# Three LayerNorm steps moved from VectorE to GpSimd, and four squares made one

### What is the reference?

```python
x = x + _layernorm(mixer(_layernorm(x)))        # stage one
x = x + _layernorm(ffn(_layernorm(x)))          # stage two
# mixer, x being the normalised input
xx = jnp.pad(x, ((0, 0), (1, 0), (0, 0)))[:, :-1]
xk = x * time_mix_k + xx * (1.0 - time_mix_k)   # xv, xr alike
# xk, xv, xr -> three 1024x1024 products -> a scan over time -> a product
# ffn
h = jnp.einsum('btd,hd->bth', x, absmean(W_fc))   # 1024 -> 4096
h = jax.nn.gelu(h, approximate=False)
h = layernorm(h, ln_w, ln_b)                      # over the 4096
return jnp.einsum('bth,dh->btd', h, absmean(W_proj))
```

### What was edited?

In stage one three elementwise operations of `stA` over 2048 columns go from VectorE to GpSimd: the subtraction of the mean, the multiplication by the inverse deviation, and the difference to the shifted tile. In stage two the squares of the 4096 hidden features, four GpSimd operations over 2048 columns, each waiting for its own quarter, become one over 8192 columns that waits for all four; the matmuls that sum the squares wait for that one.

```diff
@@ stA
-        P.op("vector", lambda e, xt=xt: e.tensor_tensor(
+        P.op("gpsimd", lambda e, xt=xt: e.tensor_tensor(
                 out=v3(s1), in0=v3(xt), in1=b3(muB), op=ALU.subtract),
              reads=[xtB, muBB], writes=[s1B], tag=f"lnsub{ti}")
-        P.op("vector", lambda e: e.tensor_tensor(
+        P.op("gpsimd", lambda e: e.tensor_tensor(
                 out=v3(xln), in0=v3(s1), in1=b3(rstdB), op=ALU.mult),
              reads=[s1B, rstdBB], writes=[xlnB], tag=f"lnmul{ti}")
...
-        P.op("vector", lambda e: e.tensor_sub(out=s1[:, :], in0=xln[:, :], in1=sqx[:, :]),
+        P.op("gpsimd", lambda e: e.tensor_sub(out=s1[:, :], in0=xln[:, :], in1=sqx[:, :]),
              reads=[xlnB, sqxB], writes=[s1B], tag=f"diff{ti}")
...
@@ emit_ln_stats of stage two
-            qb_ = sqBl[min(c * len(sqBl) // nchunks, len(sqBl) - 1)]
...
-                 reads=[qb_, onescB], writes=[pb[4][1]], tag=f"{tag}_sumsq")
+                 reads=[sqB_, onescB], writes=[pb[4][1]], tag=f"{tag}_sumsq")
...
@@ stH2
-        for g in range(4):
-            o = g * 8 * TT
-            P.op("gpsimd", lambda e, o=o: e.tensor_mul(
-                    out=h2b[:, o:o + 8 * TT], in0=hb[:, o:o + 8 * TT],
-                    in1=hb[:, o:o + 8 * TT]),
-                 reads=[hbG[g]], writes=[h2bG[g]], tag=f"p2hsq{ti}_{g}")
-        emit_ln_stats(hb, hbG, h2b, h2bG, HC, f"p2l2_{ti}")
+        P.op("gpsimd", lambda e: e.tensor_mul(out=h2b[:, :], in0=hb[:, :], in1=hb[:, :]),
+             reads=list(hbG), writes=[h2bB], tag=f"p2hsq{ti}")
+        emit_ln_stats(hb, hbG, h2b, h2bB, HC, f"p2l2_{ti}")
```

More of the change, by code:

```diff
@@ L689, in emit_phase2 @@
     m2 = A.mark()
-    h2b, h2bB_whole = A.alloc("p2_h2b", 128, HC * TT, BF16)
-    h2bG = [P.buf("sbuf", h2bB_whole.start + g * 8 * TT * 2,
-                  h2bB_whole.start + (g + 1) * 8 * TT * 2, f"p2_h2b_g{g}") for g in range(4)]
+    h2b, h2bB = A.alloc("p2_h2b", 128, HC * TT, BF16)
     A.reset(m2)
@@ L761, in emit_ln_stats @@
         srcBl = srcB if isinstance(srcB, list) else [srcB]
-        sqBl = sqB_ if isinstance(sqB_, list) else [sqB_]
         for c in range(nchunks):
```

### What does the profiler show before the change?

How to read it: one execution, slowest core, us unless ns; L and a number is a source line. 1 busy time by engine, 2 the same in 40 slices (tenths; PEclk the granted TensorE clock), 3 DMA queues, 4 the chain that set the end, 5 groups by cost and what they waited for, 6 DMA issues and landing times.

```text
span 9181.6 us, 67144 instructions; the slowest of 8 cores (9163.2 to 9181.6 us)
## 1 busy us (share of the span) xinstructions
PE 4539.8 (49%) x21204; PEld 2281.1 (25%) x21204; DVE 3584.9 (39%) x3470; ACT 2492.7 (27%) x3966; POOL 1474.5 (16%) x908
## 2 busy tenths in 40 slices
PE   2323333333211565655655577455475745556475
PEld 1212121222100444544544433111121211111121
DVE  4555555545422444344344333332404042431403
ACT  2121222222144111111111111244353524335352
POOL 2323232323200111111111100011010101001010
PEclk8666666666655777777777788656676565665656
DMA  3101010100053000000000221301000011101000
GB/s 64 28 14 28 14 27 15 25 17 15 18 119 97 18 19 10 19 10 19 19 10 19 60 74 65 92 23 36 28 20 25 12 52 31 31 11 37 27 14 11
DMA packets 135814, 292.11 MB, mean 32 GB/s; under 512 B 9456, under 2 KB 66800, under 8 KB 133424
## 3 DMA queue, kind: packets, MB, share of 16 engines
q0 software_dynamic: 53376, 128.23, 6.1%
q1 hardware_dynamic: 82096, 159.59, 5.8%
HBM read 231.20 MB, written 92.41 MB: 35 GB/s over the span
## 4 chain that ended last, share of the span: by engine, by line
PE 40%; DVE 29%; ACT 14%; issue 7%; POOL 5%; DMA 3%; DVEq 2%; POOLq 1%; ACTq 1%; SPq 0%
PE pb L1383 5%; PE pb L452 5%; PE pb L840 5%; PE pb L883 5%; PE pb L1362 4%; ACT p_ptb L1369 3%; DVE p_hb L870 2%; DVEq L178 2%; DVE p_s L860 2%; DVE p_s L865 2%; PE pb L1443 1%; PE pb L1524 1%; PE pb L1044 1%; DVE p_s L434 1%; PE pb L1056 1%
## 5 line engine op out<-in xcount | busy, mean ns | idle before, releaser
L1362 PE MATMUL pb<-p_qa,p_khw 65*128 65x512 bf16 x1280 | 618.5, 540 | 390.8 <-ACT p_ptb L1369 383.2
L1369 ACT ACTIVATE p_ptb<-pb 128x512 bf16<-128x512 f32 x1280 | 695.1, 593 | 363.3 <-PE pb L1362 322.9
L883 PE MATMUL pb<-p_hb,p_wpq 128*128 128x256 bf16 x4096 | 529.9, 297 | 493.4 <-DVE p_hb L870 493.4
L1406 DVE TENSOR_SCALAR p_rbc<-p_rbc 64x512 f32<-64x512 f32 x128 | 53.7, 419 | 1366.6 <-ACT p_rbc L1402 1366.6
L1373 POOL TENSOR_SCALAR_AFFINE_SELECT p_ptb<-p_ptb 128x512 bf16<-128x512 bf16 x512 | 301.4, 612 | 1748.9 <-ACT p_ptb L1369 1747.2
L1383 PE MATMUL pb<-p_ptb,p_vse 128*65 128x512 bf16 x1280 | 563.5, 588 | 28.0 <-POOL p_ptb L1373 27.7
L883 PEld LDWEIGHTS pb<-p_hb,p_wpq 128*128 128x128 bf16 x4096 | 426.9, 105 | 603.4 <-issue 526.1
L840 PE MATMUL pb<-p_xln,p_wfq 128*128 128x256 bf16 x4096 | 481.4, 282 | 11.2 <-ACT p_hb L846 5.7
L840 PEld LDWEIGHTS pb<-p_xln,p_wfq 128*128 128x128 bf16 x4096 | 411.6, 101 | 87.0 <-issue 28.0
L349 PE MATMUL pb<-p_xb,p_onesc 128*1 128x256 bf16 x256 | 45.5, 338 | 735.6 <-ACT p_xb L403 725.8
L1362 PEld LDWEIGHTS pb<-p_qa,p_khw 65*128 65x128 bf16 x1280 | 124.5, 105 | 871.4 <-issue 864.9
(11 more groups left out here) (285 smaller groups left out, 8813.3 us busy)
## 6 DMA issues: line engine op xcount, KB each, us to landing
p_khw<-kh SPq DMA_DIRECT2D x160, 256.0 KB, 3.4
p_xin<-x SPq DMA_DIRECT2D x32, 1024.0 KB, 5.3
x<-p_xin POOLq DMA_DIRECT2D x32, 1024.0 KB, 5.1
x<-p_s POOLq DMA_DIRECT2D x16, 1024.0 KB, 9.3
p_qstg<-WfcT SPq DMA_DIRECT2D x8, 2048.0 KB, 8.1
p_qstg<-WprT SPq DMA_DIRECT2D x32, 512.0 KB, 4.0
p_xin<-x SPq DMA_DIRECT2D x8, 2048.0 KB, 7.7
p_x2t<-x SPq DMA_DIRECT2D x8, 2048.0 KB, 9.3
```

The costliest lines, as they stand in the source:

```text
L883: P.op("tensor", lambda e, dc=dc, hc=hc, bank=bank: e.matmul(pb[bank][0][:, 0:TT], wpq[:, hc * D + dc * 128: hc * D + dc * 128 + 128], hb[ ...
L1362: P.op("tensor", lambda e, h=h, km=km, kb=kb, bank=bank: e.matmul(pb[bank][0][:, 0:QB], kb[0:65, km * 128: km * 128 + 128], qa[0:65, h * Q ...
L1369: P.op("scalar", lambda e, pt=pt, bank=bank: e.activation(out=pt[:, :], in_=pb[bank][0][:, 0:QB], func=AF.Exp), reads=[pb[bank][1]], write ...
```

### What were the times without the change?

| | before |
|---|---|
| time, median of 2 runs | 9241.58 us (9227.36 to 9255.81) |
| profiled execution, its time | 9183.12 us |
| span of that execution, slowest core | 9181.6 us |
| PE busy (matmuls) | 4539.8 us, 49% |
| VectorE (DVE) busy | 3584.9 us, 39% |
| ScalarE (ACT) busy | 2492.7 us, 27% |
| GpSimd (POOL) busy | 1474.5 us, 16% |
| chain that ended last, by engine | PE 40%, DVE 29%, ACT 14%, issue 7%, POOL 5%, DMA 3% |

### Faster or slower?

Slower: a run takes 1.8% more time than it did.

The changed kernel took 9462.33 us (median of 12 runs) beside 9262.04 us for the kernel before on the same chip (10 runs). The ratio is 1.0178, 95% interval 1.0145 to 1.0211; of 9262 us that is +165 us (134 to 195). The kernel is slower, and the interval has 2% in it.

A forecast was written before the change was run, and what follows sets the result against it. Where the change acts, the kernel was taken as bound by a chain handing one tile from engine to engine, not by a full engine. Stage one's 75 to 80 us and stage two's 115 made 190 us: 9432 us, range 9360 to 9490.

The forecast's parts named there:

- Slower, by some 190 us: Whole kernel: stages one and two together lose 190 us, giving 9432 us; slower by over 2% had chance 0.51.
- The moved steps free nothing: Stage one: the three moved LayerNorm steps, about 2.29 us each, lie on the chain, so leaving VectorE frees nothing usable.
- Stage one, 5 us a tile and 75 to 80 us: Three moved steps take about 11.5 us on GpSimd against 6.9; with hand-overs 5 us a tile, 75 to 80 over 16 tiles.
- Stage two, about 7 us a tile and 115 us: The wide square holds the next tile's statistics about 7 us on fifteen tiles, the last loses some 10: 115 us.
- The two engines shut each other out for a whole instruction: Stage two: VectorE and GpSimd seem to block each other; a short variance step took 3.66 us, a GpSimd square's length.
- If short VectorE steps were let through during a long GpSimd instruction, 9325 us: Alternative case: stage two costs only its last tile, the time ends near 9325 us, not slower by 2%.
- Nothing on the other side: Whole kernel: no gain offsets the 190 us, since the removed groups save only a few issues.

### Why was the prediction right, and which of its terms were off?

**The main cause.** Both halves of the change lengthen a chain that hands each tile from engine to engine. The three stage-one steps take 13.0 us on GpSimd where VectorE took 6.9 us; alone they made the kernel slower by 1.14% (0.88 to 1.40%), 115.6 us of stage one in the trace of one core. The one wide square is a single GpSimd instruction of 13.84 us, and while it runs VectorE's short step on two SBUF operands does not get in: the square of the mean, 0.41 us otherwise, took 11.78 us. Alone that made the kernel slower by 1.40% (0.93 to 1.86%), 107.5 us of stage two. Together, in another set of runs, they measured +1.78% (1.45 to 2.11%). The two percentages add up to more, 2.54%, with ends that add up to 1.81 and 3.26%; in the traces the stages do add up, 115.6 and 107.5 us with each half alone, 113.8 and 107.6 us with both.

**Slower, by some 190 us.** Right. The forecast of 9432 us, between 9360 and 9490, was met by 9462.33 us; the difference was +165 us (134 to 195), and the two stages in the trace of one core add up to +221 us. That the total came out so near is in part luck: stage one was put over 30 us too low, and the forecast started from 9241.58 us, 20 us under the median that it was then compared with. It gave slower by over 2% a chance of 0.51 and a change within 2% one of 0.47; the interval leaves open which of the two it is.

**The moved steps free nothing.** Right. With the moves alone stage one grew by 115.6 us, and the other stages changed by no more than their spread over the cores.

**Stage one, 5 us a tile and 75 to 80 us.** The mechanism was right, the size too small, for two reasons. The steps were priced from a GpSimd sum with one value repeated along the columns (3.63 us) and a product with a bf16 result (4.06 us), 11.5 us for three. The two with float32 operands took 4.50 and 4.49 us, the one with bf16 operands 4.05 us: 13.0 us, 6.2 us more than on VectorE. The trace of the kernel before held a nearer price, a GpSimd sum of two float32 operands that both change along the columns (busy, mean ns, idle before):

```profile
L574 POOL TENSOR_TENSOR p_s<-p_s,p_s 128x2048 f32<-128x2048 f32 x12 | 53.9, 4495 | 41.1 <-DVE p_s L569 41.1
```

And the first tile loses 20 us once, which was not foreseen. Timeline of the changed kernel, GpSimd, core 7, from its start:

```profile
4.36 0.92 POOL L307 DMA_DIRECT2D p_wo<-WoT  x1
...
43.35 4.49 POOL L409 TENSOR_TENSOR p_s<-p_xin,p_muB 128x2048 f32<-128x2048 f32 x1 [9.45 <-ACT p_muB L386]
68.10 4.49 POOL L412 TENSOR_TENSOR p_xln<-p_s,p_rstdB 128x2048 bf16<-128x2048 f32 x1 [20.25 <-issue]
```

The second step could start at 47.8 and starts at 68.10. The tile's first product starts at 86.98 us, before at 62.12. Of stage one's 113.8 us those are 20, and the other 94 make 5.9 us a tile.

**Stage two, about 7 us a tile and 115 us.** Right in mechanism and nearly in size. The statistics came 6.5 us later per tile (15.6 instead of 9.1 us behind the last matmul); the wide square took 13.84 us, less than the four together (14.45 us), which the forecast had put in its place. The last tile, which has no statistics of a next tile in between, was put at 10 us and lost 14: from the first sum matmul to the last it took 21.2 us instead of 7.15, with 11.09 us of waiting for the square:

```profile
5339.24 3.65 PE L763 MATMUL pb<-p_hb,p_onesc 128*1 128x256 bf16 x32
5353.98 6.47 PE L769 MATMUL pb<-p_h2b,p_onesc 128*1 128x256 bf16 x32 [11.09 <-POOL p_h2b L847]
```

15 times 6.5 and 14 make 111 us; the stage showed 107.6.

**The two engines shut each other out for a whole instruction.** The forecast read this from one coincidence, a VectorE step of 3.66 us that ended with a GpSimd square, and the runs bear it out. The same trace held a plainer one in stage one: a VectorE copy of 8 columns per partition, whose two twins right before it took 0.15 and 0.17 us, took 3.58 us beside a GpSimd sum of 3.63 us, and the two ended together.

```profile
1122.69 3.63 POOL L538 TENSOR_TENSOR p_s<-p_k,p_u 128x2048 f32<-128x2048 f32 x1 [12.05 <-DVE p_bbx L526]
...
1122.77 3.58 DVE L534 COPY p_cbb<-p_bbx 128x8 f32<-128x8 f32 x1
```

With four squares of 3.6 us that start as late as the wide one the kernel lost 0.58% (0.28 to 0.89%), and each short step waited for at most one square; with sixteen pieces it lost nothing (0.9965, 0.9926 to 1.0004), and no step waited for over 0.7 us. The added time of a tile follows the length of the GpSimd instruction in the way, not its start and not the total of GpSimd's work, which was longest (20.50 us) in the kernel with the lowest median. The Trainium skill's page "SBUF — State Buffer", section "Who interferes with whom", states the rule: an instruction of VectorE with two SBUF inputs contends with a GpSimd instruction that reads SBUF, whoever comes first has the shared ports for its whole instruction, and the other fully blocks. The traces agree: 11.78 us for two SBUF inputs, and 0.41 us for a step that reads PSUM inside the same square.

**If short VectorE steps were let through during a long GpSimd instruction, 9325 us.** Then stage two would have lost only its last tile; the step of 11.78 us settles that they are not.

**Nothing on the other side.** Right as far as the traces show: stages three and four, the same code in both kernels, were 14 us shorter on that core, and over the cores of one execution they differ by as much (3935.4 to 3950.4 us before).

### What carries over to other kernels?

Before moving a step from VectorE to GpSimd, ask whether it stands on the chain: there only its length counts, and for float32 operands of 128 by 2048 that was 4.5 us against 2.3, whatever VectorE's idle time. Judge a GpSimd instruction by its length as well as by its result: while it runs, VectorE's steps with two SBUF operands wait, and some with one, so next to a chain of short VectorE steps a long instruction is worth cutting into short pieces, even when the pieces take longer in all. An instruction of VectorE that lasts far longer than its twins in the same trace is a wait in disguise; look at what GpSimd ends at that moment.

### What did the runs show of the hardware that was not expected?

- GpSimd's price depends on its operands more than VectorE's. For 128 by 2048, two float32 operands that change along the columns took 4.50 us, two bf16 operands with a float32 result 4.05 us, the bf16 square 3.60 us; VectorE took 2.29 us for each of the three moved steps. The Trainium skill's page "GPSIMD Engine Reference", section "Elementwise — side-by-side cycle accounting", has 4497 ns against 2293 ns for a float32 sum of this length, which is what the traces show for the subtraction of the mean.
- A step with one SBUF operand is held as well: the addition of epsilon, 0.28 us otherwise, took 3.53 us between the four late squares. The reciprocal, with one SBUF operand too, was not held: it took 1.74 us in all 48 places, also where, with the square cut into sixteen late pieces, it ran inside their block (4136.05 to 4137.79, the block until 4149.13). What tells the two apart was not tried.
- At the start GpSimd was held until 67.5 to 69.0 us on all eight cores, in the kernel before and in the changed one. The last weight load from GpSimd's queue was issued at 4.36 us and landed 60.8 us later, at about 65 us. In both kernels the held instruction is the first that uses the result of the GpSimd instruction right before it. Before, that cost 9 us where nothing waited; with the moved steps on GpSimd it cost 20 us on the chain. What exactly holds it was not tried.
